# Shared down products in other banks, small routing work moved into the blocks, GpSimd's last weight split and its gathers reordered

**Profiler page.** How to read it: one execution, slowest core, us unless ns; L and a number is a source line. 1 busy time by engine, 2 the same in 40 slices (tenths; PEclk the granted TensorE clock), 3 DMA queues, 4 the chain that set the end, 5 groups by cost and what they waited for, 6 DMA issues and landing times.

```text
span 235.6 us, 4551 instructions
## 1 busy us (share of the span) xinstructions
PE 217.5 (92%) x1474; PEld 186.9 (79%) x1474; DVE 149.8 (64%) x333; ACT 117.7 (50%) x233; POOL 122.8 (52%) x112
## 2 busy tenths in 40 slices
PE   3999999999999999999877999999999999999930
PEld 2787777788899999997766888888988898888920
DVE  2499998999978989798976693463333343343310
ACT  3577777736847566687133524433344434443220
POOL 3233322563799999989445004654645564463222
PEclk9999999999999999999998899999999999999995
DMA  6975354022223345350024102222432244322311
GB/s 206 321 254 199 113 141 153 0 67 70 67 89 100 127 156 159 90 175 29 0 83 154 56 0 47 45 46 47 64 73 46 47 57 65 59 45 27 42 23 22
DMA packets 12916, 20.97 MB, mean 89 GB/s; under 512 B 2048, under 2 KB 7808, under 8 KB 12896
## 3 DMA queue, kind: packets, MB, share of 16 engines
q1 hardware_dynamic: 9248, 15.71, 20.6%
q0 software_dynamic: 3648, 4.98, 13.4%
HBM read 16.10 MB, written 4.59 MB: 88 GB/s over the span
## 4 chain that ended last, share of the span: by engine, by line
PE 77%; DVE 11%; DMA 3%; issue 2%; ACT 2%; POOL 2%; POOLq 1%; ACTq 0%; SPq 0%; DVEq 0%
PE bankQ L245 7%; PE bankQ L247 7%; PE bankQ L246 7%; PE bankR L378 6%; PE bankP L245 6%; PE bankS L245 6%; PE bankP L247 6%; PE bankP L246 6%; PE bankS L247 6%; PE bankS L246 6%; PE bankR L564 3%; PE bankR L416 2%; PE bankP L349 2%; PE bankS L534 2%; DMA out_dram<-probs,tok 2%
## 5 line engine op out<-in xcount | busy, mean ns | idle before, releaser
L1444 POOL DMA_INDIRECT out_dram<-probs,tok x19 | 30.4, 1600 | 52.2 <-ACT probs L819 38.9
L1426 POOL TENSOR_TENSOR reg<-raw,reg 128x768 fp32r<-128x768 f32 x16 | 30.9, 1938 | 3.6 <-ACT reg L768 3.2
L1435 POOL DMA_INDIRECT probs<-x2d,tok x19 | 20.3, 1068 | 13.6 <-ACT tok L810 9.0
L245 PE MATMUL bankS<-reg,hT 128*128 x76 | 21.6, 284 | 1.8 <-DVE hT L1223 1.8
L1223 DVE TENSOR_TENSOR hT<-bankR,hT 128x512 fp32r<-128x512 f32 x19 | 13.1, 690 | 15.1 <-ACT hT L803 15.1
L819 ACT ACTIVATE probs<-bankS,wgt_tab 128x256 f32<-128x256 f32 x14 | 6.6, 474 | 32.2 <-DMA out_dram<-probs,tok 18.3
L246 PE MATMUL bankS<-reg,hT 128*128 x76 | 21.5, 283 | 0.0
L247 PE MATMUL bankS<-reg,hT 128*128 x76 | 21.5, 283 | 0.0
L1214 DVE TENSOR_TENSOR gT_lo<-bankS,gT_hi 128x256 fp32r<-128x256 f32 x19 | 8.0, 422 | 20.7 <-ACT gT_hi L789 20.7
L1394 POOL TENSOR_TENSOR w_lo<-raw,w_hi 128x512 fp32r<-128x512 f32 (+1 forms) x8 | 9.7, 1216 | 19.2 <-ACT w_hi L691 16.3
L245 PE MATMUL bankP<-reg,gT_hi 128*128 x40 | 17.8, 445 | 0.0
(11 more groups left out here) (266 smaller groups left out, 677.9 us busy)
## 6 DMA issues: line engine op xcount, KB each, us to landing
raw<-ffn_dram SPq DMA_DIRECT2D x18, 384.0 KB, 3.2
raw<-kvq_dram SPq DMA_DIRECT2D x6, 384.0 KB, 4.8
probs<-wo_dram SPq DMA_DIRECT2D x8, 256.0 KB, 2.7
x_sb<-x_dram SPq DMA_DIRECT2D x1, 1024.0 KB, 8.1
x2d<-xn SPq DMA_DIRECT2D x8, 128.0 KB, 1.7
out_dram<-x_sb SPq DMA_DIRECT2D x8, 128.0 KB, 1.8
raw<-kvq_dram SPq DMA_DIRECT2D x2, 256.0 KB, 3.5
probs<-x2d,tok POOLq DMA_INDIRECT x19, 2.9
```

Source lines behind the costliest of these rows:

```text
L245: eng.matmul(acc, l_hi, r_hi, start=start, stop=False, **kw)
L1426: pool.tensor_tensor(lo, raw[:, m % RS, :], hi.bitcast(F32), ALU.subtract).then_inc(wf_lo, 1)
L1435: pool.indirect_dma_start(out=x_blk[:, i % 4, :], out_offset=None, in_=x2d[:, :], in_offset=bass.IndirectOffsetOnAxis(ap=tok[:, i:i + 1], ...
L1444: pool.indirect_dma_start(out=out[:, :], out_offset=bass.IndirectOffsetOnAxis(ap=tok[:, i:i + 1], axis=0), in_=y_blk[:, i % 4, :], in_offs ...
```

**Timings so far.**

| | before |
|---|---|
| median of 3 runs | 236.86 us |
| the profiled execution, its time | 237.34 us |
| the profiled execution, its span | 235.6 us |
| PE busy | 217.5 us (92%) |
| DVE, ACT, POOL busy | 149.8, 117.7, 122.8 us |
| granted TensorE clock, mean | 0.982 |
| granted clock from 123 to 128 us, and from 128 to 133 us | 1.00, 0.66 |
| shared_split on VectorE (L1055), the first two, started at 111.68 and 113.07 us | 1.39 and 2.24 us |
| shared_split, the last two, started at 120.03 and 122.68 us | 0.69 us each |
| GpSimd's last three weight splits (L1426) | 107.90 to 114.76 us |
| first up product of block 0 starts | 129.38 us |

**Computes.**

```python
x = x + tanh(g_xattn) * xattn(layernorm(x), ctx_1024, ...)   # 4 x 256 tokens, D = 256, 16 heads, 64 keys
def _L0_ffn_ref(x, gate_w, w1, w3, w2, sw1, sw3, sw2):       # on layernorm(x); E = 4, TOPK = 2, H = 512, shared HS = 256
    probs = softmax(xt @ gate_w.T)
    topk_weight, topk_idx = top_k(probs, 2)
    combine = zeros((T, 4)).at[rows, topk_idx].add(topk_weight)
    y = sum(combine[:, e:e+1] * swiglu(xt, w1[e], w3[e], w2[e]) for e in range(4))
    return y + swiglu(xt, sw1, sw3, sw2)
x = x + tanh(g_ffn) * _L0_ffn_ref(layernorm(x), ...)
```

**Patch.**

`sd_ps` names the bank of each of the eight shared down products: tiles 4 and 5 get the first halves of bankQ and bankR, so the waits of tiles 4 to 7 change. `shared_down(1)` and `turn_block(0)` move. On VectorE `choose(1)` and `weigh(0)` go into block 0, the second group's spots into block 1, its selection and lists into block 2; the second token table moves from block 2 to 3. On ScalarE `raise_e(1)` goes into block 0 and the token columns are read in another order. GpSimd waits for the first list ahead of its last weight split, and in the loop over the blocks `gather(i + FIRST)` behind `scatter(i)` becomes `gather(i + FIRST - 1)` from i = 1 on.

```diff
--- before.py
+++ after.py
@@ -191,7 +191,8 @@
         su_ps = [(bankP[:, 0, :], bankP[:, 1, :]), (bankQ[:, 0, :], bankR[:, 0, :])]
         turn_ps = bankS[:, 0, :]
         y_acc = bankS[:, 1, 0:D]
-        sd_ps = [bankQ[:, 1, 0:D], y_acc]
+        sd_ps = [bankQ[:, 1, 0:D], y_acc, bankQ[:, 1, 0:D], y_acc,
+                 bankQ[:, 0, 0:D], bankR[:, 0, 0:D], bankQ[:, 1, 0:D], y_acc]
 
         x2t_ps = [bankS[:, int(n == NT - 2), 0:D] for n in range(NT)]
         pv_acc = [{NT - 3: bankP[:, 0, 0:D], NT - 2: bankP[:, 1, 0:D]}.get(n, y_acc) for n in range(NT)]
@@ -471,13 +472,18 @@
 
                 hf = n // 4
                 pe.wait_ge(s_lo, JS * (hf + 1))
-                wait(pe, xf_ok, n - 1)
+                if n in (2, 3):
+                    pe.wait_ge(xf_ok, n - 1)
+                if n == 4:
+                    pe.wait_ge(s_gate, 2 * JS)
+                if n in (6, 7):
+                    pe.wait_ge(xf_ok, n - 3)
                 if n == 0:
                     pe.wait_ge(settled, 1)
                 if n == 1:
                     pe.wait_ge(lg_rd, NT - 1)
                 for j in range(JS):
-                    mm = split3(pe, sd_ps[n % 2], sT[hf][:, 0, j, cols(n % 4)], sT[hf][:, 1, j, cols(n % 4)],
+                    mm = split3(pe, sd_ps[n], sT[hf][:, 0, j, cols(n % 4)], sT[hf][:, 1, j, cols(n % 4)],
                                 w_hi[:, j, UPC:FFC], w_lo[:, j, UPC:FFC], j == 0, j == JS - 1)
                 mm.then_inc(s_dn, 1)
 
@@ -647,17 +653,17 @@
             shared_up(2, 1)
             gate_logits(7)
             shared_down(0)
-            shared_down(1)
             token_table(0)
             shared_up(3, 0)
             shared_up(3, 1)
+            shared_down(1)
             shared_down(2)
             shared_down(3)
             e = [expert_of(0)]
             shared_down(4)
             shared_down(5)
+            turn_block(0)
             shared_down(6)
-            turn_block(0)
             shared_down(7)
             pe.wait_ge(wf_lo, NM)
 
@@ -666,7 +672,7 @@
                     turn_block(i + 1)
                 if i == 1:
                     pe.wait_ge(xf_ok, NT)
-                if i == 2:
+                if i == 3:
                     token_table(1)
                 up_block(i, e[i], lambda: turn_hidden(i - 1) if i > 0 else None)
                 if i == 0:
@@ -904,14 +910,13 @@
             split_w(17)
             shared_split(1)
             shared_silu(2)
+            shared_split(2)
             c = [tokens_of(0)]
-            shared_split(2)
             shared_silu(3)
             c.append(tokens_of(1))
             shared_split(3)
             for i in range(2, FIRST - 1):
                 c.append(tokens_of(i))
-            raise_e(1)
             split_block(0)
             c.append(tokens_of(FIRST - 1))
 
@@ -920,14 +925,15 @@
                     split_block(i + 1)
                 if i > 0:
                     split_hidden(i - 1)
+                if i > 2 and i + FIRST - 2 - (i == 3) < NBLK:
+                    c.append(tokens_of(i + FIRST - 2 - (i == 3)))
+                silu_block(i)
                 if i == 0:
+                    raise_e(1)
                     act.activation(warm[:, :], mhalf[:, 0:1], ACT.Silu)
-                if i > 1 and i + FIRST - 1 - (i == 2) < NBLK:
-                    c.append(tokens_of(i + FIRST - 1 - (i == 2)))
-                silu_block(i)
                 if i > 0:
                     out_block(i - 1, c[i - 1])
-                if i == 2:
+                if i == 3:
                     c.append(tokens_of(FIRST + 1))
             split_hidden(NBLK - 1)
             out_block(NBLK - 1, c[NBLK - 1])
@@ -1057,7 +1063,7 @@
 
             def add_shared(n):
                 dve.wait_ge(s_dn, n + 1)
-                dve.scalar_tensor_tensor(xtile(n), sd_ps[n % 2], tg[:, 1:2], xtile(n), ALU.mult, ALU.add).then_inc(xf_ok, 1)
+                dve.scalar_tensor_tensor(xtile(n), sd_ps[n], tg[:, 1:2], xtile(n), ALU.mult, ALU.add).then_inc(xf_ok, 1)
 
             def below_largest(h):
                 t0, t1 = GROUPS[h]
@@ -1093,7 +1099,7 @@
                 dve.tensor_scalar(keep16[:, t0:t1, :], rank[:, t0:t1, :], 2.0, None, ALU.is_lt).then_inc(keep_ok, 1)
                 dve.tensor_scalar(rest[:, t0:t1, :], rank[:, t0:t1, :], 2.0, None, ALU.is_ge).then_inc(wpart, 1)
                 dve.tensor_scalar(keep[:, t0:t1, :], rank[:, t0:t1, :], 2.0, tg[:, 1:2], ALU.is_lt, ALU.mult).then_inc(wpart, 1)
-                dve.wait_ge(wpart, h * 8 + 1)
+                dve.wait_ge(wpart, h * 3 + 1)
                 dve.tensor_tensor(rest[:, t0:t1, :], rest[:, t0:t1, :], from_end[:, t0:t1].unsqueeze(2).to_broadcast([P, nt, NE]),
                                   ALU.mult).then_inc(wpart, 1)
 
@@ -1102,7 +1108,7 @@
                 a, z = t0 * NE, t1 * NE
                 k = h * 9 + 5
                 dve.wait_ge(place_done, h + 1)
-                dve.wait_ge(wpart, h * 8 + 3)
+                dve.wait_ge(wpart, h * 3 + 3)
                 dve.tensor_tensor(place[:, a:z].rearrange("p (t e) -> p t e", e=NE), place_ps[h][:, t0:t1, :], rest[:, t0:t1, :],
                                   ALU.add).then_inc(route, 1)
                 dve.tensor_scalar(count_i[:, :], count_ps[h], float(h * (P - 1)), None, ALU.add).then_inc(settled, 1)
@@ -1129,7 +1135,7 @@
             def weigh(h):
                 t0, t1 = GROUPS[h]
                 a, z = t0 * NE, t1 * NE
-                n, k = z - a, h * 8 + 3
+                n, k = z - a, h * 5 + 6
                 dve.wait_ge(lexp_ok, h + 1)
                 dve.tensor_reduce(lsum[:, t0:t1], lexp[:, t0:t1, :], AX.X, ALU.add).then_inc(wpart, 1)
                 dve.wait_ge(wpart, k + 1)
@@ -1342,40 +1348,42 @@
             read_logits(6)
             shared_split(1)
             select(0)
-            list_first()
             shared_gate(2)
             read_logits(7)
+            list_first()
             read_tokens(0)
             add_shared(0)
+            shared_gate(3)
             shared_split(2)
             add_shared(1)
-            below_largest(1)
-            shared_gate(3)
+            shared_split(3)
             add_shared(2)
-            shared_split(3)
             add_shared(3)
             add_shared(4)
-            weigh(0)
+            split_block(0)
             add_shared(5)
-            split_block(0)
             add_shared(6)
             add_shared(7)
-            choose(1)
+            below_largest(1)
 
             for i in range(NBLK):
                 if i + 1 < NBLK:
                     split_block(i + 1)
-                if i == 2:
+                if i == 0:
+                    choose(1)
+                if i == 3:
                     read_tokens(1)
                 if i > 0:
                     split_hidden(i - 1)
                 gate_block(i)
                 if i == 0:
                     settle(1)
+                    weigh(0)
+                if i == 1:
+                    read_weights(0)
                     spots(1, 4, 6)
                     spots(1, 6, 8)
-                if i == 1:
-                    read_weights(0)
+                if i == 2:
                     select(1)
                     list_rest()
                 if i == 4:
@@ -1490,13 +1498,14 @@
             scale_x2(7)
             split_w(15)
             split_w(16)
+            pool.wait_ge(list_ok, 1)
             split_w(17)
             for i in range(FIRST):
                 gather(i)
             for i in range(NBLK):
                 scatter(i)
-                if i + FIRST < NBLK:
-                    gather(i + FIRST)
+                if i > 0 and i + FIRST - 1 < NBLK:
+                    gather(i + FIRST - 1)
 
 
 # ---- launch: lays the inputs out, one core ----
```

**Outcome.** The kernel now needs 4.1% more time.

| | before | changed |
|---|---|---|
| median of 4 runs | 236.28 us | 246.29 us |
| all runs | 235.29 to 236.88 us | 244.73 to 248.44 us |
| the profiled execution, its time | 237.34 us | 248.44 us |
| its span | 235.6 us | 246.7 us |
| PE busy | 217.5 us (92%) | 220.0 us (89%) |

The ratio is 1.041, 95% interval 1.0358 to 1.0463: slower, by 10.0 us between the medians.

The account below looks back on a forecast made before the run. The prediction took TensorE to bound the kernel from the first expert block on. From 236.9 us it took 4.0 off at the front and added 10.7 for seven gather waits: 243.6, taken as 243 us, range 238.5 to 248.

Parts of the forecast that it names:

- The step that carried it: Steady-state blocks: a gather lands 6.4 us after the turn, but is needed at the next, after 4.85 us: 1.5 us late.
- Every second block, not every block: Turns 5 to 17: a wait shifts the next gather less than its need, so seven waits, two blocks taking 4.85 + 6.4 us.
- What a wait costs: Turns 5 to 17, every second one: 1.5 us per wait, with data landing 2.9 us after issue; seven make 10.7 us.
- I expect the clock to hold: Blocks from turn 5 on: the granted clock stays up through waits so far apart, so no clock loss was added.
- The front: Before the first expert block: second wait with its clock, 3.3 us, and 0.7 us of the first go, 4 us off.
- What could have made it not slower: Seven waits under 0.5 us each and the front's full 4 us, ending at 235.5 us; faster by over 1%: 0.12, within 1%: 0.11.

**Why the prediction was right, and where its terms were off.**

**The main cause.** The changed kernel is 10.0 us slower because each gather is issued behind the scatter one block later than before, so that in every second block its tokens arrive after TensorE wants to turn them. With only the order of the gathers put back, the changed kernel took 232.69 us in place of 246.29 (12.5 us by the ratios to the kernel before, as the two times are from different occasions); with only that order changed, the kernel before took 246.42 and 248.32 us in its two fastest runs, in place of 235.44. Everything else in the change is a gain, of 2.75 us against the kernel before on the same chip (235.44 - 232.69).

**The step that carried it held.** The prediction added up, from one turn to the next scatter, the gather behind it and its landing, 6.4 us, and set it against the 4.85 us to the next turn. The trace of the changed kernel shows 6.31 us: the turn at 188.75, the scatter at 190.30, the gather at 192.19, and the waiting turn at 195.06 us. By the Trainium skill, "DMA: Bandwidth & Descriptors", section "Anatomy of one DMA — SWDGE (gpsimd) path", a DMA issued from GpSimd has a fixed cost of about 2.0 us, mostly completion. The 2.8 to 2.9 us from issue to landing in these traces are more than that; they contain the 1.06 to 1.09 us of the instruction on GpSimd, and no run here divides the rest.

**Every second block, not every block.** The prediction said that seven waits come, in every second block, since a wait delays the next turn more than it delays the next gather. Seven came. Two blocks took 11.25 us between the turns at 183.81 and 195.06 us, and 11.23 to 11.30 us in the kernel with the new order alone. The reason held as well: the down product ahead of a late turn is made before the wait, so its scatter starts 0.11 us behind that turn (195.17 against 195.06 us) instead of 1.55, and the gather behind it is in time, with next to nothing to spare: it had 2.97 us. One of the seven is not the work of the new order, however. The tokens of block 5 are late in the changed kernel because their token column comes late from the moved routing work, and with the old order of gathers that wait stayed, at 1.3 us. The order made six.

**What a wait costs was set too low, since only the median landing was counted.** The prediction took 7 x 1.5 = 10.7 us. A plain wait does cost 1.55 us (11.25 - 9.70). But in the profile of the changed kernel the stretch from the first late turn (146.01) to the last (220.36) took 74.35 us, and 59.23 us with the old order: 15.1 us over six waits, 2.5 each. Three of its gathers landed after 3.8, 4.3 and 4.0 us instead of 2.9, which adds 0.9, 1.4 and 1.1 us. The first of them falls on a block that also makes the weight table, a step of 10.63 us with the old order, so there only some 0.7 us of the plain wait are left. In the kernel before the largest landing was 4.9 us and held up no turn, as a block of slack hid it.

**"I expect the clock to hold" failed.** The granted clock was 0.66 for 5 us after the wait of 2.79 us, and 0.88 and then 0.77 over the 10 us around the wait of 2.40 us. The two steps behind them took 12.82 and 12.89 us instead of 11.25, 1.6 us each. In the kernel with the new order alone it was 0.71 for 5 us after a wait of 2.14 us. After the waits of 1.04 to 1.42 us the steps show no such loss. So late landings and clock together make up 3.4 + 3.2 = 6.6 of the 15.1 us: they are what the sum lacked.

**The front: the total was near, its parts were not.** The prediction took 4 us off the path before the first block, 2.3 us of waits and 1.7 us of a lower clock behind them. In the profiled executions the first up product starts 4.4 us earlier, at 124.97 instead of 129.38 us. But 0.4 us of that were there before TensorE came to the shared down products (111.21 against 110.78 us at the shared up product ahead of them), and the lower clock belongs to that one execution of the kernel before. The kernel before with only the new order of gathers has the same two waits, of 1.23 and 1.60 us, and its clock behind them stayed at 1.00: it came to the first up product at 128.13 us, and its first block took 3.25 us from there to the next turn, against 4.21. So the clock was not a cost of these waits in every execution, while the waits themselves gave more than 2.3 us: against 128.13 us the changed kernel is 3.2 us ahead at the first up product, and 3.6 with the old order of gathers. That the two errors nearly cancel is luck.

One part of this gain is measured by itself. With GpSimd's last weight split no longer held behind the first list, the kernel with the old order took 234.46 us in place of 232.69, that is 1.8 us more. Its mark is the second shared split on VectorE, 2.24 us instead of 0.67. The Trainium skill, "SBUF — State Buffer", section "SBUF: two separate sides", says that VectorE, in an instruction with two SBUF inputs, and GpSimd share a pair of ports under an exclusive lock, and that the loser blocks for the whole instruction. The traces agree: 2.24 us is 1.57 us above 0.67, less than one GpSimd split there (three took 6.87 us, 2.3 each), as it would be for an instruction that starts while the other one runs. What the other banks and the moved small work bring each was not taken apart.

**The sum.** At the first late turn, the wait there included, the changed kernel was 4.1 us ahead of the kernel before, by the two profiled executions. From there on it lost 15.1 us; 15.1 - 4.1 = 11.0 us, and the spans differ by 246.7 - 235.6 = 11.1 us. The medians differ by 10.0 us, where the prediction's terms gave 10.7 - 4.0 = 6.7. The prediction was 243 us with a range of 238.5 to 248, and the measured 246.29 us lies in it, in part by luck: six plain waits are only 8.4 us here and not 10.7, which took off some of the 6.6 us of late landings and clock that the sum lacked.

**What could have made it not slower** was a gather chain short enough for waits under 0.5 us. The smallest wait seen was 1.04 us.

**What to carry to other kernels.**

When the order of issues on one engine is changed, count for each transfer the whole chain in front of it (the output, the scatter that goes first, then its own landing) and set it against the time to its use, which here was 6.3 us against 4.85. A transfer with one stage less of slack costs more than its median lateness: its slow landings, which held up nothing before, come onto the path (three of them here added 3.4 us), and behind each of the three longest waits, 2.1 to 2.8 us, the granted clock was lower for a while. Before a good bundle of edits is dropped, look for the one that spoils it: here the rest of the change gains 1.2% over the kernel before.

**What the runs showed of the hardware.**

The time from the issue of a gather of 128 rows to its landing varied from 2.7 to 5.5 us in one kernel, most at 2.8 to 2.9 us; what makes some land late was not tried. The granted clock fell after all three TensorE waits of 2.14 to 2.79 us (0.66 to 0.77 over a stretch of 5 us behind), and held through waits of 1.0 to 1.4 us that stood two blocks apart. Between these it went either way: with waits of 1.22 and 1.61 us within 5 us it fell to 0.66 in the profiled execution of the kernel before, and with waits of 1.23 and 1.60 us at the same place it stayed at 1.00 in the kernel with only the order changed. What decides was not tried. An instruction of VectorE with two SBUF inputs took 0.67 us alone and 1.40 or 2.24 us beside GpSimd's splits, and GpSimd's split took 1.84 us held back and 2.3 us beside them.
